# The last product gives y as one row of 64 on one partition, stored as one contiguous piece

## The diff under test

`y` becomes one row of 64 on one partition. In the last product the two sides change places: the column of `top3` is stationary and `t2` moves. The copy from PSUM to SBUF then has 1 partition x 64 elements, and the store goes from the 64 neighbouring elements of that partition to the 64 neighbouring elements of `out`.

```diff
-            y = sb(place, "y", [P, 1])
+            y = sb(place, "y", [1, OWN])
...
-        y_mix = top_mix[0:OWN, 0, 0:1]
+        y_mix = top_mix[0:1, 0, 0:OWN]
...
             sp.wait_ge(y_made, 1)
-            sp.dma_start(out, y[0:OWN]).then_inc(y_stored, 16)
+            sp.dma_start(out.rearrange("b o -> o b"), y[:]).then_inc(y_stored, 16)
             sp.wait_ge(y_stored, 16)
...
             act.wait_ge(y_mixed, 1)
-            act.activation(y[0:OWN], y_mix, ACT.Copy).then_inc(y_made, 1)
+            act.activation(y[:], y_mix, ACT.Copy).then_inc(y_made, 1)
...
             for h in range(TOP2 // P):
                 pe.wait_ge(t2_made[h], 1)
-                mm = pe.matmul(y_mix, t2[:, h], top3[:, h:h + 1], start=(h == 0), stop=(h == TOP2 // P - 1))
+                mm = pe.matmul(y_mix, top3[:, h:h + 1], t2[:, h], start=(h == 0), stop=(h == TOP2 // P - 1))
             mm.then_inc(y_mixed, 1)
```

## What the kernel has to compute

```python
e = jnp.stack([tbl_f[ids[:, f]] for f in range(39)], axis=1)      # 512 x 39 x 32
z = three_layers_of_pair_products(e, W0, W1, W2, b0, b1, b2)      # 512 x 400
h = jnp.concatenate([z, dense_ctx], axis=1)                       # 512 x 416
h = jnp.maximum(h @ W_top1 + b_top1, 0.0)                         # 512 x 512
h = jnp.maximum(h @ W_top2 + b_top2, 0.0)                         # 512 x 256
y = h @ W_top3                                                    # 512 x 1
```

## Baseline

| what | value |
|---|---|
| time, median of 3 runs | 394.64 us (394.22 to 396.45) |
| the profiled execution's own time | 397.73 us |
| its span on the slowest core (core 5) | 395.9 us |
| spans of the 8 cores | 388.7 to 395.9 us |
| TensorE, VectorE, ScalarE busy on core 5 | 89%, 86%, 59% |
| store of y on core 5: its issue begins | at 388.83 us |
| store of y, from issue to landing, by core | 6.1 to 6.6 us |

### Its profile

How to read it: one execution, slowest core, us unless ns; L and a number is a source line. 1 busy time by engine, 2 the same in 40 slices (tenths; PEclk the granted TensorE clock), 3 DMA queues, 4 the chain that set the end, 5 groups by cost and what they waited for, 6 DMA issues and landing times.

```text
span 395.9 us, 6026 instructions; the slowest of 8 cores (388.7 to 395.9 us)
## 1 busy us (share of the span) xinstructions
PE 351.0 (89%) x2363; PEld 346.4 (87%) x2363; DVE 340.2 (86%) x226; ACT 231.6 (59%) x638; POOL 28.4 (7%) x29
## 2 busy tenths in 40 slices
PE   0038499897999999999999999999999999999992
PEld 0027499797999999999999999999999999999992
DVE  1237688799999999999999999999999999999820
ACT  1023445494759495858495856576576767575720
POOL 5787000000000000000000000000000000000000
PEclk9999699999999999999999999999999999999997
DMA  7484779999749666776868192986546372810000
GB/s 198 81 224 102 231 217 246 271 243 244 181 126 240 184 168 173 189 196 154 191 148 246 42 260 76 244 225 174 151 126 183 94 220 58 240 37 0 2 0 0
DMA packets 24100, 63.21 MB, mean 160 GB/s; under 512 B 7415, under 2 KB 12955, under 8 KB 23969
## 3 DMA queue, kind: packets, MB, share of 16 engines
q1 hardware_dynamic: 20079, 57.49, 54.8%
q10 hardware_dynamic: 3226, 5.03, 4.4%
q0 software_dynamic: 768, 0.32, 0.7%
HBM read 60.66 MB, written 2.17 MB: 159 GB/s over the span
## 4 chain that ended last, share of the span: by engine, by line
PE 73%; DMA 13%; DVE 5%; SPq 4%; issue 2%; POOL 1%; ACT 0%; ACTq 0%
PE mix L681 70%; DMA x_rows<-gathered 7%; DMA fields<-x_rows 4%; DVE z_lo L613 2%; PE mix L696 2%; SPq L297 2%; DVE z L607 1%; POOL gathered L430 1%; SPq L289 1%; DVE w_split L574 1%; DMA gathered<-table,table_rows 1%; SPq L318 1%; DMA all_ids<-ids 1%; PE mix L703 0%; PE mix L737 0%
## 5 line engine op out<-in xcount | busy, mean ns | idle before, releaser
L681 PE MATMUL mix<-w_split,z_hi 126*128 126x400 f32 (+2 forms) x1104 | 223.7, 352 | 26.7 <-ACT z_hi L452 26.7
L681 PEld LDWEIGHTS mix<-w_split,z_hi 126*128 126x128 f32 (+2 forms) x1104 | 199.5, 192 | 27.0 <-issue 26.4
L452 ACT ACTIVATE z_hi<-z 126x1792 fp32r<-126x1792 f32 (+5 forms) x91 | 136.8, 1503 | 100.4 <-DVE z L607 100.4
L613 DVE TENSOR_TENSOR z_lo<-z,z_hi 126x1792 fp32r<-126x1792 f32 (+5 forms) x91 | 161.6, 1777 | 0.3 <-ACT z_hi L452 0.3
L607 DVE TENSOR_TENSOR z<-fields,hidden 126x1792 f32<-126x1792 f32 (+3 forms) x81 | 145.3, 1794 | 7.9 <-PE mix L681 5.2
L681 PEld LDWEIGHTS mix<-w_split,z_lo 126*128 126x128 f32 (+2 forms) x1104 | 137.2, 193 | 14.6 <-DVE z_lo L613 14.3
L681 PE MATMUL mix<-w_split,z_lo 126*128 126x200 f32 (+2 forms) x1104 | 139.2, 276 | 10.5 <-DVE z_lo L613 10.5
L503 ACT ACTIVATE mix<-mix,bias 100x32 f32<-100x32 f32 x176 | 45.1, 258 | 0.0
L503 ACT ACTIVATION_READ_ACCUMULATOR mix<-mix,bias 100x1 f32 x176 | 36.4, 207 | 0.0
L459 ACT ACTIVATE copied<-mix 128x400 f32<-128x400 f32 x24 | 12.1, 505 | 41.0 <-PE mix L681 28.5
L607 DVE TENSOR_TENSOR z<-pairs,x_own 117x1792 f32<-117x1792 f32 (+2 forms) x10 | 16.4, 1649 | 20.3 <-DMA pairs<-x_rows 20.3
(11 more groups left out here) (25 smaller groups left out, 23.5 us busy)
## 6 DMA issues: line engine op xcount, KB each, us to landing
fields<-x_rows SPq DMA_DIRECT2D x16, 882.0 KB
fields<-x_rows SPq DMA_DIRECT2D x16, 756.0 KB
fields<-x_rows SPq DMA_DIRECT2D x16, 640.0 KB, 12.0
pairs<-x_rows SPq DMA_DIRECT2D x6, 819.0 KB
hidden<-hidden_rows SPq DMA_DIRECT2D x16, 252.0 KB
w_raw<-w SPq DMA_DIRECT2D x3, 700.0 KB, 14.0
hidden<-hidden_rows SPq DMA_DIRECT2D x16, 128.0 KB, 9.6
w_raw<-w SPq DMA_DIRECT2D x3, 600.0 KB, 13.2
```

Source lines behind the costliest of these rows:

```text
L452: act.activation(z_hi[k % Z_SLOTS][area(k)], z[k % Z_SLOTS][area(k)], ACT.Copy).then_inc(hi_made, 1)
L613: dve.tensor_tensor(z_lo[k % Z_SLOTS][area(k)], z[k % Z_SLOTS][area(k)], z_hi[k % Z_SLOTS][area(k)].bitcast(F32), ALU.subtract).then_inc(l ...
L681: mm = pe.matmul(place[:, b, 0:len(halves) * MIX], part[k % Z_SLOTS][rows, i, P * b:P * (b + 1)], w[layer][rows, halves[0]:halves[-1] + 1, ...
```

## A guess before measuring

The serial end of every core, chiefly the 6.6 us store, was taken to count in full: 394.64 - 4.1 + 0.2 = 390.7 us, raised to 391.0 us; range 389.2 to 394.8.

## Measured

New time over old: 0.9862, so faster.

The changed kernel took 389.32 us (median of 6 runs, 388.92 to 390.25), the kernel before 394.32 us in 6 runs beside it. The ratio is 0.9862, with a 95% interval of 0.984 to 0.9884: 4.6 to 6.3 us less.

The account below looks back on a forecast made before the run.

Parts of the forecast that it names:

- Nothing runs beside the end, so all of a saving there counts: Serial end of every core (last product, copy, store, wait): whatever is saved or lost there goes into the time in full.
- The landing of one piece, forecast at 2 to 3 us from its issue: Store of y at the end: landing falls from 6.6 us to 2 to 3 us, so 3.6 to 4.6 us come off.
- an early store of gathered rows: Store in pieces of 128 bytes, landing 1.74 us behind its issue; taken as sign that HBM stores can be confirmed sooner.
- a further 0.3 us for a landing that might not fall all the way: Allowance on the store's landing: the sum of 390.7 us was put a little higher, to 391.0 us.
- An issue that stays near half a microsecond: Issue of the last store of y: expected to stay near half a microsecond.
- 0.1 to 0.2 us more for product and copy: Last product and copy: about 0.07 us more on TensorE and at most 0.15 us more for the copy.
- the other 64-column form: A matmul form moving 64 columns through TensorE, 275 ns, used to forecast the new product against 207 ns for the old.
- 80 packets are 64 pieces of 4 bytes and 16 for the semaphore: Store of y before: reading of its 80 packets as 64 of 4 bytes, one for each partition, and 16 for the semaphore.
- Why 64 pieces wait so long: many engines writing to the same 256 bytes: Store of y before: long wait is for confirming many 4-byte writes by many engines to the same 256 bytes of HBM.
- The way to the other side: Rival at the store: fixed price of writing to `out`, or 64 pieces serial on one engine; 395.5 us; no separate chance.

## Review

### Why the prediction was right in its direction and its main term too small

The main cause, outright: the store of y went out as 64 pieces of 4 bytes side by side and now goes out as one piece of 256 bytes, and SyncE's wait for its landing, the last thing on every core, fell from 5.6 to 6.1 us to 0.8 to 0.9 us. Two kernels show it. With the column product kept and only the store made one piece (of another row) the kernel took 389.26 us, against 395.47 us for the kernel before run beside it; the whole change took 389.32 us against 394.32 us. With the row product kept and the store put back into 64 pieces it took 396.43 us, against the same 395.47 us.

Point by point:

- **Nothing runs beside the end, so all of a saving there counts.** This held. From the issue of the store to the end of the span a core took 6.8 us before and 1.5 us after (means of 8 cores), 5.2 us less; the medians of the runs differ by 5.0 us, and the ratio gives 5.4 us with an interval of 4.6 to 6.3. The stores began at 384.1 and 384.2 us (medians), so the cores as a group gained nothing ahead of the store.
- **The landing of one piece, forecast at 2 to 3 us from its issue: the step that failed.** It takes 1.1 us. When twelve more stores were put behind that of y, each waited for, one piece of 256 bytes took 1.08 to 1.14 us from its issue to the issue of the next store. The forecast was taken from an early store of gathered rows that landed 1.74 us after its issue, though that store has many rows on many partitions and runs beside other transfers. A store of 16 pieces of 16 bytes takes 1.67 us by itself. The two waits were not measured from the same point either. The 6.6 us of the store of y count from the beginning of its issue, the 1.74 us from the end of an issue that began 0.34 us earlier, so like for like the early store took 2.1 us. The issue in the chain of waits (start us, us, what), ahead of a landing that counts from 14.75 us:

```profile
14.41 0.30 SPq L318
```

  The 6.6 us were those of the slowest cores; the mean of the 8 cores is 6.3 us, so the term is 6.3 less 1.1, or 5.2 us. The forecast of 391.0 us held a further 0.3 us for a landing that might not fall all the way. The Trainium skill's page "DMA: Bandwidth & Descriptors", section "Latency and other measured facts", puts the least round trip to HBM at about 0.8 us for tiny transfers, whatever their size; the wait of 0.8 to 0.9 us agrees with it.
- **An issue that stays near half a microsecond.** It did not: SyncE's issue took 0.27 us in place of 0.54. This is part of the 5.2 us, which stand where 3.6 to 4.6 were forecast; the rest is the wait behind the issue.
- **0.1 to 0.2 us more for product and copy.** The direction was right and the size too large. With 64 columns moving a matmul took 217 ns where 207 stood before, and from first to last matmul the product still took 0.48 us; the 275 ns of the other 64-column form, which the forecast went by, was not a guide to these. The copy rose from 164 to 213 ns. Together 0.05 us.
- **80 packets are 64 pieces of 4 bytes and 16 for the semaphore.** It holds as far as counts can tell: one piece gave 2 packets, 61 pieces gave 62, 62 pieces gave 64, and 64 pieces read from one partition gave 80. The same page of the Trainium skill, section "Why a DMA increments its semaphore by 16 and not by 1", says that a DMA is spread over the largest number of engines up to 16 that divides the slowest dimension larger than 1 on both of its sides. The packets seen agree for 64, 62 and 61 pieces: 80, 64 and 62 packets, or 16, 2 and 1 for the semaphore.
- **Why 64 pieces wait so long: many engines writing to the same 256 bytes.** One half of it held. It is writing to HBM that costs (the same 64 pieces to SBUF took 1.7 us), and closeness matters: 6.43 us side by side, 2.88 us at a stride of 8 bytes, 1.64 us at 16 (shortest times). The other half fell: 61 such pieces, which made a single semaphore packet and so by this reading used one engine, took 7.7 us or more. The number of engines still plays some part, as 62 pieces on two engines took 4.85 us at least and 64 on sixteen 6.43 us, but not the one that was given to it. What in the memory makes close pieces wait is not shown by any run.
- **The way to the other side: a fixed price of writing to the output, or 64 small pieces one after another on one engine.** Neither came. One piece to the same output was waited for 0.8 to 0.9 us, and its store made 2 packets in all.

The range reached down to 389.2 us, just under the 389.32 us measured; with the ratio taken on the earlier median of 394.64 us the time is 389.19 us. The forecast's own terms gave at most 4.6 us for the store, so the measured saving lies at the very edge of the range and outside the sum behind it. The saving was 5.0 to 5.4 us, 1.4 to 1.5 times the 3.6 us forecast.

### What to carry to other kernels

Look at the last store of a kernel as a term of its own: in the trace, the stretch from its issue to the end of the span, with no engine busy, is paid in full. If its packets are many and tiny and lie side by side in HBM, give the last result a layout in which one partition holds the contiguous piece; when the product can give a row in place of a column, that costs next to nothing (0.05 us here) and here the store in one piece took 5.2 us off the end. For the price of the new form take the nearest small transfer on idle queues, or measure one by itself, and not a store of another shape under load.

### What the runs showed of the hardware

- A store of one 256-byte piece to HBM takes 1.1 us from issue to the next issue. 64 pieces of 4 bytes cost 6.4 us at least side by side (6.3 us in one store to the output) and 1.6 us at least once their starts are 16 bytes or more apart.
- Over 16, 32, 48 and 64 side-by-side pieces each further 4-byte piece adds about 0.11 us to the shortest time; 61 and 62 pieces lie off this line (7.71 and 4.85 us). 8 or 16 pieces take 1.1 to 1.3 us at best.
- The packets of such a store are on the engines for a few tenths of a microsecond. On core 5 of the kernel before all 80 lie between 389.9 and 390.5 us and none after that, while the landing came at about 395.4 us. So no busy share shows this time, and only the wait for the landing does.
- Stores of small pieces show a further wait of up to 8.6 us over the shortest time of their form (64 pieces of 4 bytes side by side: 15.0 us against 6.4), in part on the same tensor and core again (64 pieces of 64 bytes, stored twice: 6.2 to 7.1 us on cores 0 and 7 both times, 1.64 to 1.66 us on the others; in another kernel 8.1 to 8.4 us on the even cores). Pieces of 512 bytes did not show it in the one store made with them (1.8 us on all 8 cores). Its cause is open.
- The Trainium skill's page "DMA: Bandwidth & Descriptors", section "Specifications", gives 512 bytes as the least size for full rate, with a read-modify-write below. Pieces of 16 bytes side by side took 1.63 us at best here, and of 512 bytes 1.8 us, so that limit did not order the shortest times of a single small store; the distance between the starts of the pieces did. The further wait was seen with pieces of 4 to 256 bytes and not with 512, in 8 stores only, so whether the limit bears on it is open.
